# Split-product spectra of the context in the first pass of a fused attention and feed-forward kernel

**Profiler page.** How to read it: one execution, slowest core, us unless ns; L and a number is a source line. 1 busy time by engine, 2 the same in 40 slices (tenths; PEclk the granted TensorE clock), 3 DMA queues, 4 the chain that set the end, 5 groups by cost and what they waited for, 6 DMA issues and landing times.

```text
span 716.5 us, 12463 instructions
## 1 busy us (share of the span) xinstructions
PE 673.5 (94%) x3910; PEld 486.2 (68%) x3910; DVE 492.7 (69%) x1121; ACT 421.5 (59%) x773; POOL 379.5 (53%) x465
## 2 busy tenths in 40 slices
PE   8789999999989787999999999999999999998894
PEld 4336565555556466788787887787887878876672
DVE  3678887888866686577677776776776777757412
ACT  3657777868646763755846746657558467454110
POOL 1446999997766425255345354553553453554423
PEclk8789999999999999999999999999999999999998
DMA  7223444353234421202302212122122022021000
GB/s 247 73 99 105 135 135 156 119 162 104 59 104 128 140 60 44 57 30 59 90 30 59 60 58 59 46 71 59 33 55 88 29 59 63 25 60 30 1 15 30
DMA packets 32118, 54.36 MB, mean 76 GB/s; under 512 B 5296, under 2 KB 7088, under 8 KB 32080
## 3 DMA queue, kind: packets, MB, share of 16 engines
q1 hardware_dynamic: 32080, 53.90, 25.1%
HBM read 36.84 MB, written 8.39 MB: 63 GB/s over the span
## 4 chain that ended last, share of the span: by engine, by line
PE 82%; DVE 9%; issue 3%; ACT 2%; POOL 1%; SPq 1%; DMA 1%; POOLq 0%; DVEq 0%; ACTq 0%
PE ps_b L1169 8%; PE ps_b L1171 7%; PE wide L1169 7%; PE ps_b L1170 7%; PE wide L1171 6%; PE wide L1170 6%; PE ps_b L1214 4%; PE bank L1281 4%; PE wide L1271 4%; PE ps_a L1214 4%; PE ps_b L1353 4%; PE ps_a L1169 2%; PE ps_a L1171 2%; PE ps_a L1170 2%; PE wide L1407 2%
## 5 line engine op out<-in xcount | busy, mean ns | idle before, releaser
L708 POOL TENSOR_TENSOR va<-mv,small 128x1 f32<-128x1 f32 x80 | 15.6, 195 | 156.5 <-DVE mv L1155 77.8
L682 ACT ACTIVATE stage<-wide 128x512 f32<-128x512 f32 x32 | 17.4, 596 | 92.4 <-PE bank L1501 92.4
L794 POOL TENSOR_TENSOR y_l<-y,y_h 128x512 fp32r<-128x512 f32 x16 | 20.6, 1290 | 71.2 <-ACT y_h L589 71.2
L1169 PE MATMUL ps_b<-down_h,ht_h 128*128 128x512 f32 x128 | 52.9, 413 | 3.4 <-DVE ht_l L1142 2.7
L1039 DVE RECIPROCAL y<-ps_b 128x256 f32<-128x256 f32 x32 | 55.9, 1747 | 0.0
L1169 PE MATMUL wide<-up_h,t_h 128*128 128x512 f32 x128 | 53.0, 414 | 1.1 <-DVE t_l L1113 1.1
L612 ACT ACTIVATE probs<-wide 128x1024 f32<-128x1024 f32 x32 | 32.8, 1026 | 33.8 <-PE wide L1407 33.8
L1171 PE MATMUL wide<-up_h,t_l 128*128 128x512 f32 x128 | 51.1, 399 | 0.0
L1170 PE MATMUL wide<-up_l,t_h 128*128 128x512 f32 x128 | 50.8, 397 | 0.0
L1171 PE MATMUL ps_b<-down_h,ht_l 128*128 128x512 f32 x128 | 50.2, 392 | 0.0
L1170 PE MATMUL ps_b<-down_l,ht_h 128*128 128x512 f32 x128 | 50.1, 391 | 0.0
(11 more groups left out here) (212 smaller groups left out, 2123.1 us busy)
## 6 DMA issues: line engine op xcount, KB each, us to landing
q_stack<-qt_h SPq DMA_DIRECT2D x128, 64.0 KB, 2.0
x_in<-in_x SPq DMA_DIRECT2D x16, 256.0 KB, 2.6
ctx_t<-in_ctx SPq DMA_DIRECT2D x16, 256.0 KB, 2.6
x_res<-in_x SPq DMA_DIRECT2D x16, 256.0 KB, 2.7
x_in<-x_rows SPq DMA_DIRECT2D x16, 256.0 KB, 2.6
ctx_t<-in_ctx_turned SPq DMA_DIRECT2D x16, 256.0 KB, 2.9
x_res<-x_rows SPq DMA_DIRECT2D x16, 256.0 KB, 2.9
out<-stage SPq DMA_DIRECT2D x16, 256.0 KB, 2.9
```

The source lines that it names most:

```text
L1169: pe.matmul(out_ps, w_hi, m_hi, start=start, stop=False)
```

**Old kernel.**

| what | value |
|---|---|
| time, median of 3 runs (lowest, highest) | 717.83 us (713.28, 718.7) |
| time of the profiled execution; its span | 718.4 us; 716.5 us |
| busy over the span: TensorE, VectorE, ScalarE, GpSimd | 94%, 69%, 59%, 53% |
| granted TensorE clock, mean over the span | 0.976 |
| first pass, about | the first 205 us |
| one body of the first pass (chain of waits: starts of the correlations at 179.98 and 191.46 us) | 11.48 us |
| window of 160 to 200 us, busy: TensorE, VectorE, ScalarE, GpSimd | 40.0, 33.8, 29.7, 28.0 us |
| granted clock, windows 0 to 40, 40 to 80, 80 to 120 us | 0.83, 0.91, 1.00 |

**Reference program.**

```python
def _autocorrelation(Q, K, V):                 # Q = layernorm(x), K = V = ctx
    ...
    qf = jnp.fft.fft(q, axis=2)
    kf = jnp.fft.fft(k, axis=2)
    corr = jnp.fft.ifft(qf * jnp.conj(kf), axis=2).real
    w, idx = jax.lax.top_k(corr.transpose(0, 1, 3, 2), topk)      # topk = 8
    w = jax.nn.softmax(w, axis=-1)
    for i in range(topk):
        g = jnp.minimum(idx[:, :, None, :, i] + pos, L - 1)
        out = out + w[:, :, None, :, i] * jnp.take_along_axis(v, g, axis=2)
...
x = x + _L0_xattn_ref(_layernorm(x), ctx, ctx)
x = x + _L0_ffn_ref(_layernorm(x), lora_A, lora_B, W, bias, lora_weights)
x = x + _L1_xattn_ref(_layernorm(x), ctx, ctx, Wq, bq, Wk, bk, Wv, bv, Wo, bo)
x = x + _L1_ffn_ref(_layernorm(x), gate_w, up_w, down_w, fc1_w, fc2_w, expert_w, gamma, beta)
```

**Change tried.** The context tile is split: ScalarE copies it to `c_h` (float32r) and VectorE subtracts that from it into `c_l`. Two thirds of what `dft` holds for K and V is split in the same way once, ahead of the loop and in its first body. The spectra of K and V are then each three products per batch (high by high, high by low, low by high), six matmuls of float32r on 64 partitions, in place of two in plain fp32. The next context is loaded when the split is done and not when V's spectrum is, one tile further ahead. The second pass is as before.

```diff
+        dft_h, dft_l = one("dft_h", [P, 2 * P], F32R), one("dft_l", [P, 2 * P], F32R)
@@ SyncE, body
-                t = i + 3
-                if live(t) and t > 0:
-                    sp.wait_ge(S["v_ps"], t)
+                t = i + 4
+                if live(t):
+                    sp.wait_ge(S["c1_lo"], t)
                     sp.dma_start(ctx_t[:], rows(ctx_rows, t)).then_inc(S["ctx_loaded"], 16)
@@ ScalarE, ahead of the loop
+            act.wait_ge(S["dft_loaded"], 16)
+            act.activation(dft_h[:], dft[:, K0:W0], ACT.Copy).then_inc(S["dft_hi"], 1)
@@ ScalarE, body, between the exponential and xn1
                     act.activation(weight[:], weight[:], ACT.Exp).then_inc(S["exp_s"], 1)
                 t = i + 3
                 if live(t):
+                    act.wait_ge(S["ctx_loaded"], 16 * (t + 1))
+                    wait(act, S["v_ps"], t)
+                    wait(act, S["c1_lo"], t)
+                    act.activation(c_h[:], ctx_t[:], ACT.Copy).then_inc(S["c1_hi"], 1)
                     act.wait_ge(S["nb1_s"], t + 1)
                     wait(act, S["q_ps"], t)
                     act.activation(xn1[:], x_in[:], ACT.Identity, bias=nb1[:], scale=rs1[:]).then_inc(S["xn1_s"], 1)
@@ VectorE, end of body
+                t = i + 3
+                if live(t):
+                    if t == 0:
+                        dve.wait_ge(S["dft_hi"], 1)
+                        dve.tensor_tensor(dft_l[:], dft[:, K0:W0], dft_h[:].bitcast(F32), ALU.subtract
+                                          ).then_inc(S["dft_lo"], 1)
+                    dve.wait_ge(S["c1_hi"], t + 1)
+                    wait(dve, S["v_ps"], t)
+                    dve.tensor_tensor(c_l[:], ctx_t[:], c_h[:].bitcast(F32), ALU.subtract).then_inc(S["c1_lo"], 1)
@@ TensorE
+            def context(out_ps, col):
+
+                products = ((dft_h, c_h), (dft_h, c_l), (dft_l, c_h))
+                for n, (w, m) in enumerate(products):
+                    for b in range(2):
+                        k = slice(SEQ * b, SEQ * (b + 1))
+                        last = pe.matmul(out_ps[:, D * b:D * (b + 1)], w[k, col - K0:col - K0 + P], m[k, :],
+                                         start=(n == 0), stop=(n == len(products) - 1))
+                return last
...
-                    pe.wait_ge(S["ctx_loaded"], 16 * (t + 1))
+                    pe.wait_ge(S["c1_lo"], t + 1)
                     wait(pe, S["vsw_s"], t)
-                    transform(ps_b, K0, ctx_t).then_inc(S["k_ps"], 1)
+                    context(ps_b, K0).then_inc(S["k_ps"], 1)
...
-                    transform(ps_b, V0, ctx_t).then_inc(S["v_ps"], 1)
+                    context(ps_b, V0).then_inc(S["v_ps"], 1)
```

More of the change, by code:

```diff
@@ L240, in build @@
             stage_hi stage_lo
-            nm1_s nb1_s nm2_s nb2_s x_loaded ctx_loaded res_loaded bn1_s mv1_s va1_s rs1_s xn1_s
+            dft_hi dft_lo c1_hi c1_lo nm1_s nb1_s nm2_s nb2_s x_loaded ctx_loaded res_loaded bn1_s mv1_s va1_s rs1_s xn1_s
             q_ps qf_s k_ps prod_s v_ps vf_s vsw_s corr_ps tops_s shift_s exp_s rep_s sum_s inv_s sub_s wgt_s
```

**Outcome.** The edit cost 0.84% of the run time.

The changed kernel takes 721.92 us (median of 20 runs, 718.98 to 727.63) against 716.62 us for the kernel before in the same measurement (712.72 to 721.29): a ratio of 1.0084, 95% interval 1.0061 to 1.0106, so it is slower by 4.4 to 7.6 us. The profiled execution took 721.86 us, its span 720.1 us.

The account below looks back on a forecast made before the run. TensorE was taken as tied with ScalarE's list in the first pass; 14 bodies at about 0.45 us (6.3 us) plus some 0.8 us at the start made 7 us, so 725 us, range 715 to 736 us.

Parts of the forecast that it names:

- ScalarE's list: First pass, turned weights to qf (copy of Q's spectrum): only about 0.2 us idle, so the 0.62 us copy delays both.
- The idle time that was to close: ScalarE, each first-pass body: 0.1 to 0.2 us of idle time closes, leaving about 0.45 us growth per body.
- two ways for the delay: The last copy of V, awaited by K's write of ps_b, and qf both come about 0.6 us later, delaying product and correlations.
- what TensorE's faster products give back: TensorE, K and V: 0.69 us per spectrum instead of 0.86 to 1.06, some 0.4 us a body, little on the loop.
- The halves of the two batches run side by side: TensorE's split spectra: side by side 0.69 us each; otherwise 1.38 us, a body about 1.1 us longer and near 734 us.
- VectorE had the room: VectorE, first-pass body: the added 0.68 us fits into its 1.28 us wait for qf.
- 14 bodies at 0.45 and 0.8 us at the start: First pass: 6.3 us over 14 full bodies, plus some 0.8 us for splitting the first tile and matrix; 7 us.
- The earlier load of the context: Context load, first pass: helps in the strongest opposite case, with ScalarE's slack and TensorE's 0.4 us kept in 15 bodies: 712 us.

**Why the prediction was right.**

The forecast was 725 us, 7 us more than before, with a chance of 0.50 for slower by over 1% and 0.38 for within 1%. The change costs 0.84%, 4.4 to 7.6 us, so it is the second of these that came. The mechanism, a copy in ScalarE's list that lengthens each body, held. Two terms of the sum were off, and in part they cancelled.

**The main cause: one copy of 0.62 us on ScalarE, in a loop that was as long as TensorE's own.** In the first pass TensorE looked like the only bound: it was busy without a gap, and the chain of waits named it alone. The forecast said that ScalarE's list, from the turned weights to the copy of Q's spectrum, had only about 0.2 us of idle time, so that a copy put into it lengthens the body. The trace of the kernel before bears this out at one place: K's weight loads began 0.11 us after the last copy of V had ended (188.42 and 188.31 us), as they do in the changed kernel (0.12), and only Q's matmuls, which ran until 188.73, hid it. With that copy alone added to the kernel before, the body grew from 11.48 to 11.98 us, with TensorE's and VectorE's lists unchanged. With the same copy moved in the changed kernel to a stretch in which ScalarE sat idle 2.9 us, the body fell from 11.82 to 11.49 us and the time was 716.33 us. The loop runs from the output product on TensorE through x1 and its statistics (VectorE), four small operations on GpSimd and seven instructions on ScalarE (the new copy is one) to the last copy of V out of PSUM, which K's spectrum must await because both use one PSUM tile, and back to the output product. From the copy-alone body, 11.98 less the 0.52 us that the copy adds to the chain is 11.46 us: next to the 11.48 us of TensorE's own sum. This 11.46 is worked out, and was not seen as a chain of its own.

**The idle time that was to close.** The forecast took 0.1 to 0.2 us off the 0.62 us of the copy, for idle time of ScalarE that closes. None closed: in the changed kernel as in the one before ScalarE sat idle 0.23 us ahead of xn2, waiting for GpSimd's part of the same loop. What the copy added to the chain is 0.52 us because ScalarE's next instruction began some 0.1 us before the last had ended (the copy at 185.58, the exponential until 185.69). So this term came out near its size by another way than the one named: alone, the copy cost 0.49 us a body.

**Which of two waits ends last.** The forecast named two ways for the delay: the last copy of V, which K awaits, and the copy of Q's spectrum, which the product of the spectra awaits, and it built the delay of the correlations on the second. In the changed kernel both come 0.5 us later than before, counted from the start of the correlations ahead of them, but it is the first that stops TensorE, for 0.33 us in a body. The correlations then follow directly behind the output product, at 191.97 us in the body read. The second way was as late as the first: the product of the spectra had ended at 191.79, and the correlations' weight loads began at 191.89, 0.10 us after it, where before they had begun 0.29 us after it. Which of the two let the correlations start can't be told from this.

**The term that was mis-sized: what TensorE's faster products give back.** The forecast put 0.69 us for a split spectrum in place of 0.86 to 1.06, said that little of the saving is on the loop, and took nothing off the body for it. The split products alone, with one tile's halves for all, took the body from 11.48 to 11.30 us, and the spectra added 0.78 and 0.90 us. In the changed kernel K's spectrum is inside the loop that binds: after a pause it adds 0.97 us split, and 1.13 us plain in the kernel before with the copy added. So a body is longer by 0.52 for the copy less 0.16 for K, less the 0.02 by which the loop was shorter than TensorE's sum: 11.82 us, as measured, 0.33 more than before where the forecast had 0.45. The same sum gives the body with the products alone, 11.46 less 0.16 = 11.30 us, as measured, and there too K's weight loads began 0.10 us after the last copy of V. So the saving may have ended at 0.18 us because that loop would go no faster, as the forecast held, and not because TensorE had no more to give; no run tells the two apart.

**The halves of the two batches run side by side.** The forecast hung on this; otherwise it gave 734 us. Six matmuls of 512 columns add 0.90 us, 0.15 each, where one on all 128 partitions adds 0.23. The Trainium skill, in "TensorE: Matmul & The Clock Gate", section "Part 3: Packing small matmuls — row/col tiling", has matmuls on different row groups of the array run at the same time. The trace agrees: the pairs of K's spectrum start at 189.13, 189.44 and 189.67 us, the last two 0.23 us apart.

**VectorE had the room.** The forecast put the subtraction into the 1.28 us in which VectorE waited for the copy of Q's spectrum. With the subtraction alone added to the kernel before the body was 11.53 us, 0.04 more, and the longest of those waits fell from 1.3 to 0.6 us.

**The sum.** The forecast had 14 bodies at 0.45 and 0.8 us at the start. Measured are 0.33 us in each of ten bodies, and 0.43 us until the first copy of Q's spectrum (9.91 against 9.48 us). If the other five steps from one tile to the next grew by as much, that is 15 x 0.33 + 0.4 = 5.4 us, within the 4.4 to 7.6 us measured; what the first five steps grew by can't be read, since the clock differs there. The earlier load of the context, which the forecast named as a help, was not tried by itself. In the two profiled executions the granted clock is 0.91 and then 1.00 in the changed kernel between 20 and 60 us and 0.83 in the one before, and the changed one is 2.65 us ahead at the sixth tile; it gives more than that back at the turn to the second pass:

```profile
240.00:260.00 20.00, 15.82 (x72) 8.66 (x72) 18.09 (x27) 14.92 (x33) 10.52 (x11) 0.83 0.32 93
...
280.00:300.00 20.00, 16.41 (x101) 13.91 (x102) 9.73 (x19) 8.71 (x17) 6.06 (x7) 0.74 0.12 34
```

These two rows are of the changed kernel; before, the clock in the same windows was 1.00 and 0.93. From the start of the sixteenth copy of Q's spectrum to that of the sixth exponential of the second pass it took 106.26 us where it had taken 102.49. With the copy alone, whose bodies are longer still, the same stretch took 102.45 us, so long bodies do not by themselves lengthen the turn. Whether the change has a part in it can't be told from one profile of each.

**What to carry to other kernels.**

An engine that is busy 100% of a stretch and alone on the chain of waits need not be the only bound: add up the list of the next engine around the loop, from the buffer it frees back to itself, and see how much idle time lies in it. A second sign is a weight load that begins, in every body, right behind the end of another engine's instruction (0.10 to 0.12 us here), though the matmuls show no gap. Here the loop was worked out to be 0.02 us shorter than the 11.48 us of the bound engine, though the engine that makes most of it was busy only 74% of the stretch (29.7 of 40 us), and a copy of 0.62 us, alone, cost 0.49 us a body where the faster products, alone, gave back 0.18. New work belongs in a stretch where the engine waits, ahead of the wait, with a second buffer if need be; the same split then cost nothing that could be measured (ratio 1.0018, 0.9976 to 1.0059).

**What the runs showed of the hardware.**

A subtraction on VectorE of two operands in SBUF and an operation of GpSimd held each other up. The subtraction took 0.68 us at its shortest. With the copy moved in the changed kernel one began at 162.54 us, while GpSimd's addition ran until 161.94 + 1.30 = 163.24, and ended at 163.78, 0.54 us later. The changed kernel shows the same:

```profile
185.94 1.30 POOL L740 TENSOR_TENSOR x<-x,b_all 128x512 f32<-128x512 f32 x1
...
186.81 0.98 DVE L1003 TENSOR_TENSOR c_l<-ctx_t,c_h 128x512 fp32r<-128x512 f32 x1
```

Here GpSimd ends at 187.24 and the subtraction at 187.79 us, 0.55 us later. In the bodies from 70 to 155 us of the changed kernel it is the other way round: the subtraction is under way first (127.72 to 128.45 us in one), and GpSimd's addition of two tiles, begun at 127.86, takes 1.72 us, where it takes 1.26 to 1.28 in the same bodies of the kernel before. The Trainium skill, in "SBUF — State Buffer", section "SBUF: two separate sides", says that such an operation of VectorE and one of GpSimd that reads SBUF lock each other out of a shared pair of ports for the whole instruction. The traces agree that the later one waits: the subtraction ends 0.54 to 0.55 us after GpSimd's end, whether it began 0.70 or 0.42 us ahead of that end. That is 0.13 us less than the 0.68 us that it takes by itself, so that it waits for all of GpSimd's instruction isn't shown to the last tenth of a microsecond. In both kernels the delay of the subtraction cost K nothing, since the last copy of V, which K awaits too, ended later still (188.98 and 164.45 us).

What the chain of waits puts down to a spectrum depends on what is ahead of it. In plain fp32 it is 1.13 us after a pause, 1.06 behind matmuls of another kind and 0.86 behind another spectrum; split, 0.97, 0.90 and 0.76 to 0.78. So a K that is held up costs 0.2 to 0.3 us beyond the pause that TensorE shows. From the start of its weight loads to its end K took 1.00 us split and 1.16 plain after a pause, and 1.00 and 1.17 without one.
